# Seven dependent steps of a scan group in halves of 256 columns

**Trace summary.** One profiled execution on the slowest core, in us unless ns is written; L12 is line 12 of the kernel. 1 busy time (PEld: TensorE's weight loads), 2 busy tenths in 40 slices (PEclk: granted clock), 3 DMA queues, 4 the chain that ended last, 5 costly groups with the idle time before them and its releaser, 6 DMA issues. The chain is left out here.

```text
span 9170.5 us, 79096 instructions
## 1 busy us (share of the span) xinstructions
PE 6918.6 (75%) x14768; PEld 2230.4 (24%) x14768; DVE 7043.2 (77%) x10881; ACT 3425.2 (37%) x4831; POOL 5403.4 (59%) x4162
## 2 busy tenths in 40 slices
PE   6676676899766667689976666668996666666899
PEld 1111111344211111134411111113441111111344
DVE  6999999832699999974179999997417999999741
ACT  4444444122444444421244444432124444443212
POOL 6888888000688888800068888880006888888000
PEclk6666666899666666699966666669996666665999
DMA  5666666000466666600056656660005665665000
GB/s 139 165 161 161 165 162 164 34 9 16 133 168 161 159 165 163 169 23 9 16 138 169 163 157 169 161 167 19 9 16 146 165 162 160 165 161 161 19 9 18
DMA packets 363844, 1072.06 MB, mean 117 GB/s; under 512 B 43056, under 2 KB 61880, under 8 KB 361400
## 3 DMA queue, kind: packets, MB, share of 16 engines
q1 hardware_dynamic: 363448, 1068.36, 43.1%
HBM read 992.69 MB, written 75.50 MB: 116 GB/s over the span
## 5 line engine op out<-in xcount | busy, mean ns | idle before, releaser
L456 POOL TENSOR_TENSOR arena<-arena 128x512 f32<-128x512 f32 x2048 | 2715.1, 1355 | 2226.7 <-DMA arena<-scr 2208.8
L447 POOL TENSOR_TENSOR arena<-arena 128x512 f32<-128x512 f32 x2048 | 2582.4, 1268 | 853.2 <-DVE arena L1300 357.4
L901 ACT ACTIVATE p_six<-arena,a_neg 128x512 f32<-128x512 f32 x1536 | 1033.1, 685 | 2366.7 <-DVE p_six L1272 1435.9
L534 PE MATMUL p_six<-arena,w_spread 32*128 32x512 f32 x1024 | 867.5, 939 | 524.2 <-DVE arena L1229 524.0
L553 PE MATMUL p_y<-arena,gather 128*32 128x512 f32 x4096 | 813.5, 879 | 38.2 <-POOL arena L447 36.8
L528 PE MATMUL p_misc<-arena,copy_b 32*128 32x512 f32 x512 | 528.8, 1133 | 238.9 <-ACT arena L883 233.6
L1462 DVE TENSOR_TENSOR arena<-arena,img 128x512 f32<-128x512 f32 x64 | 44.1, 693 | 735.7 <-ACT arena L1063 735.7
L1247 DVE TENSOR_TENSOR p_six<-p_six,arena 128x512 f32<-128x512 f32 x512 | 356.0, 695 | 296.0 <-ACT p_six L901 160.7
L883 ACT ACTIVATE arena<-p_misc 128x512 f32<-128x512 f32 x512 | 302.8, 591 | 640.8 <-PE p_misc L528 640.8
L528 PE MATMUL p_misc<-arena,copy_c 32*128 32x512 f32 x512 | 422.5, 917 | 131.7 <-DVE arena L1217 79.5
L513 PE MATMUL p_misc<-arena,w_bc 128*128 128x512 f32 x256 | 229.7, 1051 | 387.1 <-ACT arena L856 387.1
(11 more groups left out here) (163 smaller groups left out, 12646.9 us busy)
## 6 DMA issues: line engine op xcount, KB each, us to landing
arena<-scr SPq DMA_DIRECT2D x1536, 512.0 KB, 4.9
arena<-scr SPq DMA_DIRECT2D x512, 256.0 KB, 5.1
scr<-arena SPq DMA_DIRECT2D x448, 128.0 KB, 3.6
xt<-in_x_pair SPq DMA_DIRECT2D x64, 256.0 KB, 4.9
arena<-in_x SPq DMA_DIRECT2D x4, 4096.0 KB, 12.8
out<-arena SPq DMA_DIRECT2D x32, 512.0 KB, 2.7
wx<-in_block SPq DMA_DIRECT2D x8, 1920.0 KB, 8.6
c_dsc<-in_dsc SPq DMA_DIRECT2D x1, 768.0 KB
```

Source lines behind the costliest of these rows:

```text
L447: nc.gpsimd.tensor_tensor(S[:, gi % 2, q, :], S[:, gi % 2, q, :], crep[:, buf, q, :], ALU.mult).then_inc(w_ready, 1)
L456: nc.gpsimd.tensor_tensor(g[:, gi % 2, q, :], du_s[:, q, :], brep[:, q, :], ALU.mult).then_inc(g_done, 1)
L534: mm(dec[:, q, :], w_spread[QS[q], gi % GPH, :], delta[QS[q], buf, gi // GPH, :], start=True, stop=True).then_inc(delta_mm, 1)
L901: fn(dec[:, q, :], src, ACT.Exp, scale=a_neg[:, gi:gi + 1]).then_inc(exp_done if q else exp0_done, 1)
```

**Timings so far.**

| what | before |
|---|---|
| time, median of 3 | 9,163.33 us |
| the profiled execution's own time | 9,172.35 us |
| its span | 9,170.5 us |
| VectorE busy, whole span | 7,043.2 us (77%), 10,881 instructions |
| TensorE busy, whole span | 6,918.6 us (75%) |
| GpSimd busy, whole span | 5,403.4 us (59%) |
| ScalarE busy, whole span | 3,425.2 us (37%) |
| busy in the scan of the first image, 200 to 1,600 us | VectorE 1,304.81, GpSimd 1,216.61, TensorE 939.33, ScalarE 627.18 |

**Task.**

```python
xs = jnp.concatenate([xp, xp[:, ::-1]], axis=0)
x_dbl = xs @ W_x                     # dts, Bs, Cs
def step(hst, inp):
    d_t, u_t, B_t, C_t = inp
    dA = jnp.exp(d_t[:, :, None] * A)
    hst = dA * hst + (d_t * u_t)[:, :, None] * B_t[:, None, :]
    y_t = jnp.einsum('bdn,bn->bd', hst, C_t)
    return (hst, y_t)
_, ys = lax.scan(step, h0, scan_in)  # over the 8 tokens
...
y1, y2 = (ys[:M], ys[M:])
y = y1 + y2[:, ::-1]
```

**Change tried.** Seven operations of a group, from the first addition to the addition behind the turn, are each issued as two of 256 columns, one for each token of the row (`TOKENS`). A half waits for the count before the last one, which is the same half of the step before; the halves alternate. At the turn the halves go in the order in which the exchanged token is ready. The group's count of `chain` goes from 15 to 22, and the counts that ScalarE and GpSimd wait for move with it. The operations of the other tokens' sums and the way back keep their 512 columns.

```diff
--- before.py
+++ after.py
@@ -237,11 +237,13 @@
         NORM_AT = [0, CC + 9, 2 * CC + 18]
         NORM_VEC = NORM_AT[2] + 4 + 9
         NORMS = 3
-        CPER = 15
-
-
-        USED = {3: 7, 2: 10, 1: 13}
-        BOTH = {3: 9, 2: 12, 1: 15}
+        CPER = 22
+
+
+        USED = {3: 13, 2: 17, 1: 20}
+        BOTH = {3: 16, 2: 19, 1: 22}
+
+        TOKENS = (slice(0, TILE), slice(TILE, WIDE))
         EXP_ORDER = (3, 2, 1, 0)
 
         COPY_B = ((6, 2), (6, 3), (6, 4), (7, 1))
@@ -1219,9 +1221,6 @@
 
                 return multiply, times_du
 
-            def pair(a):
-                return a.rearrange("p (a b) -> p a b", a=2)
-
             def last_step(T, gi, more):
 
                 at = (gi - 1) % GROUPS
@@ -1249,30 +1248,30 @@
                         k.after(0)
                         last_step(T, gi, gi)
                     k.after(m)
-                    m = k.step(tt(s[1], f[1], x[1], ALU.add))
+                    for h in TOKENS:
+                        k.step(tt(s[1][:, h], f[1][:, h], x[1][:, h], ALU.add))
                     if shared:
                         multiply()
-                    k.after(m)
-                    m = k.step(tt(f[2], a[2], s[1], ALU.mult))
-                    if soft:
-                        delta_step(T, nb, 1, 0)
-                    k.after(m)
-                    m = k.step(tt(s[2], f[2], x[2], ALU.add))
-                    if soft:
-                        delta_step(T, nb, 1, 1)
-                    if gi == 2 and not T.first:
-                        tile_stats(T, t)
-                    k.after(m)
-                    m = k.step(tt(f[3], a[3], s[2], ALU.mult))
-                    if soft:
-                        delta_step(T, nb, 1, 2)
-                    k.after(m)
-                    m = k.step(tt(s[3], f[3], x[3], ALU.add))
-                    k.after(m)
-                    m = k.step(tt(pair(f[4]), pair(a[3]), pair(s[3])[:, ::-1, :], ALU.mult))
+                    for n in (2, 3):
+                        for h in TOKENS:
+                            k.after(k.n - 1)
+                            k.step(tt(f[n][:, h], a[n][:, h], s[n - 1][:, h], ALU.mult))
+                        if soft:
+                            delta_step(T, nb, 1, 2 * n - 4)
+                        for h in TOKENS:
+                            k.after(k.n - 1)
+                            k.step(tt(s[n][:, h], f[n][:, h], x[n][:, h], ALU.add))
+                        if soft and n == 2:
+                            delta_step(T, nb, 1, 1)
+                        if gi == 2 and n == 2 and not T.first:
+                            tile_stats(T, t)
+                    for h, mirror in (TOKENS[::-1], TOKENS):
+                        k.after(k.n - 1)
+                        m = k.step(tt(f[4][:, h], a[3][:, h], s[3][:, mirror], ALU.mult))
                     assert m == USED[3]
-                    k.after(m)
-                    m = k.step(tt(y0, f[4], x[3], ALU.add))
+                    for h in TOKENS[::-1]:
+                        k.after(k.n - 1)
+                        m = k.step(tt(y0[:, h], f[4][:, h], x[3][:, h], ALU.add))
                     assert k.step(tt(s[3], s[3], f[4], ALU.add)) == BOTH[3]
                     k.after(m)
                     m = k.step(tt(f[5], a[2], y0, ALU.mult))
```

**Outcome.** New time over old: 0.9957, so close to no change.

| what | before | after |
|---|---|---|
| time, median | 9,163.33 us | 9,124.94 us (9,116.94 to 9,127.13) |
| ratio | | 0.9957 (95% interval 0.9944 to 0.9971) |
| the profiled execution's span | 9,170.5 us | 9,123.1 us |
| granted TensorE clock, mean of the span | 0.735 | 0.734 |
| busy from 200 to 1,600 us: VectorE, TensorE | 1,304.81, 939.33 | 1,304.29, 954.40 |

The kernel got faster by 0.43%, 38 us, where 100 were predicted; the measured time is inside the range of 9,015 to 9,165. By the ratio the gain is 27 to 51 us.

A forecast was written before the change was run, and what follows sets the result against it. The prediction took VectorE's own sequence to bound the kernel: 1.8 us a tile over 64 tiles gains 115 us, 15 come back as waits for ScalarE, leaving 100, so 9,063 us, between 9,015 and 9,165.

The forecast's parts named there:

- VectorE's own sequence is the path that sets the end: First layer's scan: VectorE, busy 1,304.81 us from 200 to 1,600 us, sets the pace, so its sequence sets the end.
- 15 us come back as longer waits for ScalarE: At group heads, where VectorE waits for ScalarE's exponentials (28.2 us in all): an estimated 15 us of the gain returns.
- A dependent step loses 0.12 us to its wait, and halves remove it: Seven cut steps: dependent ones start 0.72 us apart; pairs of halves take 0.67 without waiting, 0.29 less per ordinary group.
- The sequencer keeps up, the strongest way to the other side: VectorE's halves: 0.335 us each expected; if PSUM, wait and signal needed 0.40, about 310 us added, 9,475; slower, chance 0.17.
- The gross gain of 115 us: VectorE's steps over 64 tiles: 1.8 us a tile (5 x 0.29 + 0.2 + 0.16), 115 us before anything comes back.

**Why 38 us and not 100.**

The main cause: four of the eight groups of a tile (1, 3, 5 and 7, counted from 0) do not take their length from VectorE's steps alone. They wait, at their end or in their middle, for something that runs beside these steps, mostly a chain through TensorE or ScalarE, and return the gain as waiting; in group 4 the softplus steps already fill the gaps. With only the other three groups (0, 2 and 6) cut, the kernel took 9,138 us against 9,170 for the kernel before on the same chip, ratio 0.9963, 34 us less, where the whole change has 0.9957 and 38 us. With only the remaining five cut the ratio was 0.9985, 14 us. With ScalarE's two exponentials issued ahead of a copy that waits for TensorE, in groups 1 and 7, the same halves were worth 85 us instead of 38 (9,155.66 without the halves, 9,070.20 with them).

- **VectorE's own sequence is the path that sets the end.** The prediction took it so since VectorE is busy for 1,304.81 of 1,400 us of the scan. That is true of the lengths of groups 0, 2 and 6, which fell by 0.33, 0.26 and 0.34 us. In groups 1, 3, 5 and 7 it is not. A busy share is a mean over groups with different limits.
- **15 us come back as longer waits for ScalarE.** This is the step that failed, and the assumption above is why. A tile has 4.96 us of VectorE's waits before and 6.53 after, so what came back is 1.57 x 64 = 100 us. It was also not ScalarE alone: the mean wait behind group 1 went from 1.26 to 1.65 us, behind group 3 from 0.18 to 0.63, behind group 7 from 1.59 to 2.01, and that for a TensorE product in the middle of group 5 from 0.86 to 1.22. Each of the four grew by 0.36 to 0.45 us, no less than the 0.35 that the halves save in a group. In 1,400 us of the scan the wait for the exponentials went from 28.2 to 44.7 us and that for TensorE from 12.0 to 17.0. The prediction had the 28.2 us and spread them as a small loss; it did not ask at which groups they stand. A group that already ends on another engine's chain gains nothing from a shorter VectorE, and group 3, which had no wait behind it or at most 0.34 us, turned into such a group (0.67 us in most tiles after).
- **A dependent step loses 0.12 us to its wait, and halves remove it.** Right. Before, a dependent 512-column step started 0.72 us after the one it needs, an independent one 0.60; after, a pair of halves takes 0.66 us with no idle time ahead of it. The seven steps fell from 4.98 to 4.63 us, 0.35, where 0.29 was predicted. By the Trainium skill's page "VectorE: DVE Perf Modes", section "The DRAIN you can't avoid", a semaphore after each of eight copies costs nothing extra, and its rules for kernel authors say to minimise the number of operations and not the semaphores. Here the trace does not agree: a wait for the operation just before cost 0.12 us, and seven more operations a group took 0.35 us less.
- **The sequencer keeps up, the strongest way to the other side.** Right. Halves with operands in PSUM, a wait and a signal each follow at 0.33 us. At 0.40 us seven pairs would take 5.6 us instead of 4.98, and already at 0.36, said to eat nearly the whole gain, 5.04: the kernel would be slower.
- **The gross gain of 115 us.** A little low. A tile gained 0.62 us from head to head while VectorE's waits in it grew by 1.57 us, so its own steps gained 2.19 us, 140 us in 64 tiles.

The time of 9,125 us lies within the predicted 9,015 to 9,165 only because that range is wide: the change was worth 38 us of the 100 predicted, and the two terms erred in opposite ways, 140 us instead of 115 gained and 100 instead of 15 given back.

The chain in group 1: VectorE's second operation frees the bank, TensorE does five sets of matmuls for 8.8 us, most at 1.2 GHz, the lower of its clock's two levels (the mean granted clock of the stretch was 0.64), ScalarE copies the last result out, and only then, being next in its order, computes the exponentials of two rows for the following group, although VectorE had freed these rows 3.5 and 2.2 us before they start. That the copy's place in the order is the binding part there is shown: with the exponentials ahead of it the group went from 11.97 to 10.63 us, and with halves as well to 10.29. Group 7 is the same case in the nine of 14 tiles without a turn of the loop over tiles: 11.49 us before, 10.62 with the exponentials ahead, 10.29 with halves as well. In the five with a turn its length did not follow VectorE's steps at all: 13.77 us before and 13.86 with halves, 16.01 with the exponentials ahead and 16.01 with both. What VectorE waits for there the profile does not show. In groups 3 and 5 the other chain is only read from the trace: ScalarE's softplus steps stand ahead of the exponentials in group 3, and VectorE waits for a TensorE result in the middle of group 5. No run took those away.

One rival was that all groups gain alike and something spread over the scan, a lower granted clock above all, takes it back. Equal shares would give three groups 14 us; they brought 34. The mean granted clock was 0.735 in the profiled execution before and 0.734 after (0.731 to 0.734 in the five runs after), so a small part by this way is not excluded. Moving the exponentials alone brought 19 us although it saved 1.34 us in group 1 of every tile, 86 us in 64. Most of what took it back stands in group 2 (0.30 us, where the exponential of row 0 is still behind the copy), in group 5 (0.39, the wait for TensorE) and at the turn of the loop (2.2 us each, net 0.25 a tile); the clock fell to 0.724. Why the turn and group 5 grew is open. So is why cutting the five groups alone still gave 14 us, where groups bound by chains of fixed length would give none: of 0.19 us a tile, 0.15 stand in groups 1 and 4, 0.12 in groups 2 and 6, which were not cut, and groups 5 and 7 lost 0.09.

**What to carry to other kernels.**

Where dependent operations alternate with a wait, two interleaved half-size chains hide the wait, if a half's distance to the next (0.33 us here) is longer than the rest of its latency (0.42 us less 0.33). Before summing such a gain, measure the period of each repeated stage on the bounding engine and look at which heads it already waits: a stage that ends on a wait for work that does not hang on the shortened steps is worth nothing, and one whose other chain ends only a little earlier than VectorE is worth no more than that distance. Here an order change on another engine was worth more in company (105 us together) than the sum of the two alone (38 and 19).

**What the runs showed of the hardware.**

- With a raise of the semaphore by two instead of one on each operation, the operation waiting for it started 0.80 us after it instead of 0.72, with the same busy instructions and columns. The trace has the wait as an instruction of its own there, 2,240 more in all (64 tiles x 5 groups x 7), where a raise by one leaves it in the operation. Which of the two costs the 0.08 us was not separated. With five whole groups of eight this moved the kernel from ratio 0.9963 to 0.9997, with three from 0.9985 to 1.0097.
- A VectorE operation of 256 columns with one operand in PSUM lasts 0.41 to 0.42 us and lets an independent one start after 0.33; one of 512 columns lasts 0.68 to 0.70 and lets it start after 0.60. The fixed part seen between starts is the same, about 0.06 us (0.60 less twice 0.27, where 0.60 - 0.33 = 0.27 us is the price of 256 columns).
- Issuing the exponentials earlier went with a lower mean granted clock for TensorE: 0.734 to 0.738 for the kernel before, 0.720 to 0.724 in the fastest version on the same chip, with TensorE's busy time from 200 to 1,600 us up from 939.33 to 995.01 us.
